# Layer 1 of the last block of a DLRM tower: two of its four chunks by halves of 128 samples

## Chip, cores, metric

One core of one Trainium2 chip runs the kernel. The metric is the device time in microseconds of a whole execution; a median of several executions is given. A profile is one execution, with times from its own first instruction.

## What is computed

A recommendation tower over 2048 samples. Each sample has 26 categorical fields (rows of 128 numbers out of 26 tables) and one dense vector of 128 numbers. All pairwise dot products of these 27 vectors (351) and the dense vector make 479 features, which go through three layers:

```python
e = jnp.stack([tbl_0[ids[:, 0]], ..., tbl_25[ids[:, 25]]], axis=1)
T = jnp.concatenate([dense[:, None, :], embs], axis=1)
Z = jnp.einsum('bnd,bmd->bnm', T, T)
iu0, iu1 = jnp.triu_indices(27, k=1)
z = Z[:, iu0, iu1]
h = jnp.concatenate([z, r_dense], axis=1)
h = jnp.maximum(h @ W_top1 + b_top1, 0.0)   # 479 -> 512
h = jnp.maximum(h @ W_top2 + b_top2, 0.0)   # 512 -> 256
y = h @ W_top3                              # 256 -> 1
```

## The kernel before

The samples go in NB = 8 blocks of BS = 256, each block in TB = 2 halves of 128 samples. Per block:

- Nine fields come from small tables by one-hot products (`onehots`, L391), the other 17 by gathers of GpSimd (L356), which TensorE transposes (`transposes`, L378). ACT and DVE write them into `fieldsT`.
- `grams` (L405) makes the pairwise products in NG = 8 tiles, m = 0 to 7; tiles 0 to 3 belong to the first half, 4 to 7 to the second. ACT and DVE evict each tile (`gram_out`, L562 and L723) by quads; in the second half of the last block two quads each, into `rows` instead of `gram`.
- `move_pairs` (L262) brings the pairs of a half into `pairs` by nine DMAs. It waits until all tiles of that half are evicted. In the last block the nine are shared out over SyncE, GpSimd and ACT (`LAST_SP`, `LAST_POOL`, `LAST_ACT`): first half 5, 4 and 0, second half 3, 4 and 2.
- Layer 1 works on fp32r operands split into a high and a low part: `pairs_high` (ACT, L548) rounds, `pairs_low` (DVE, L701) subtracts. In the last block both are called per half, h = 0 and h = 1, in two instructions each (`PARTS`).
- `layer1_products` (L422 to L424) makes for one chunk c of 128 of the 512 outputs three products per tile of features (high by high, high by low, low by high). There are three tiles of pairs and one of dense features, so 12 products of 256 columns for a chunk, 9 of them with pairs.
- `layer2` (L456, f32) has C2 = 2 outputs and C1 = 4 chunks of input; each f32 product shows as two instructions. ACT evicts (`layer2_out`, L580), DVE applies the weights of layer 3 (`weighted_h2`, L707, L710), TensorE sums over partitions (`layer3`, L464), ACT evicts (L586), SyncE stores (L312).

The layers of a block run during the next block. Behind the last block they stand open. There each chunk of layer 1 has a PSUM bank of its own (`last_ps`): chunks 0 and 1 in the banks of the transposes, 2 and 3 in those of gram buffer 0. Each engine runs its list in program order. Behind the last gram tile the lists are:

- TensorE: dense products of chunks 0 and 1, layer 2 of block 6, dense products of chunks 2 and 3, layer 3 of block 6, a wait for both low parts, 36 products with pairs (`last_layer1`), layer 2, layer 3.
- ACT: two DMA issues of the second half, `pairs_high(7, 0)`, `layer2_out(6)`, `layer3_out(6)`, `pairs_high(7, 1)`, the four evictions of layer 1 (`last_layer1_out`, L566), and the outputs of layers 2 and 3.
- DVE: `weighted_h2(6)`, `pairs_low(7, 0)`, `pairs_low(7, 1)`, `weighted_h2(7)`.

## Time and profile before

| | |
|---|---|
| median of 3 runs | 398.52 us |
| lowest, highest | 397.36, 399.92 us |
| profiled execution | 399.12 us |
| its span, first to last instruction | 397.3 us |
| mean granted clock of TensorE | 0.983 |
| busy shares of PE, DVE, ACT, POOL | 93%, 59%, 45%, 71% |

The difference between the profiled execution and its span is what lies around the instructions. A busy share is an average over the whole span; the change touches only what stands behind the last gram tiles, so the views that matter are those of the last 30 us: the chain of work that ended last, the timeline of each engine there, the transfers, and the granted clock by stretch (1.00 is 2.4 GHz, 0.50 is 1.2 GHz).

### The profile page before, as it was taken

Reading aid. Unit: us, or ns where it says so; the run is one execution under the profiler, and the core shown is the slowest. Engines: PE = TensorE matmul, PEld = TensorE weight load, DVE = VectorE, ACT = ScalarE, POOL = GpSimd, SP = SyncE. Lnnn points to the kernel's source line nnn. Section 1 sums busy time; section 2 is a strip of 40 time slices with the busy share of each in tenths; the row PEclk is TensorE's granted clock in tenths of the full one; section 3 lists DMA queues with packets and bytes.
Section 4 is the critical chain, followed back from the end, with each engine's and each line's share of the span. In section 5 each row is a group of like instructions: output and inputs, shape, how many; then the busy total and the mean of one; then the engine's idle time right before and its main releaser. Section 6 shows DMA issues by size and latency. Waiting matters only on the chain.

```text
span 397.3 us, 7852 instructions
## 1 busy us (share of the span) xinstructions
PE 367.8 (93%) x2976; PEld 353.8 (89%) x2976; DVE 234.7 (59%) x502; ACT 178.3 (45%) x388; POOL 283.7 (71%) x287
## 2 busy tenths in 40 slices
PE   0867897899999999999999999999999999999976
PEld 0867687899999999999999999999999999999965
DVE  4999932786348671878348671868348671832420
ACT  3551434544364363644364363544364363644432
POOL 6787777877777777877777777877777777873320
PEclk9998969999999999999999999999999999999989
DMA  7876223252224423252224323252224323221110
GB/s 264 317 256 226 60 60 103 65 183 54 72 69 115 139 59 83 56 193 55 72 60 123 133 58 83 57 192 54 72 61 125 131 59 82 56 58 35 22 20 1
DMA packets 22530, 39.55 MB, mean 100 GB/s; under 512 B 6954, under 2 KB 14415, under 8 KB 22494
## 3 DMA queue, kind: packets, MB, share of 16 engines
q0 software_dynamic: 9184, 18.00, 17.2%
q1 hardware_dynamic: 13170, 21.00, 16.1%
q8 instruction: 24, 0.39, 0.4%
q14 instruction: 12, 0.10, 0.1%
q10 hardware_dynamic: 140, 0.07, 0.1%
HBM read 35.94 MB, written 0.01 MB: 90 GB/s over the span
## 4 chain that ended last, share of the span: by engine, by line
PE 67%; POOL 15%; issue 7%; ACT 5%; DMA 4%; SPq 1%; DVE 0%; ACTq 0%; POOLq 0%
PE layer L391 26%; PE gram_ps L405 21%; POOL rows L356 15%; PE layer L456 5%; PE turned L378 4%; PE layer L422 3%; PE layer L424 3%; PE layer L423 3%; DMA h<-in_tables 2%; ACT fieldsT L532 2%; ACT gram L562 1%; DMA pairs<-rows 1%; ACT fieldsT L525 1%; PE layer L464 1%; DMA rows<-in_table,gather_ids 1%
## 5 line engine op out<-in xcount | busy, mean ns | idle before, releaser
L356 POOL DMA_INDIRECT rows<-in_table,gather_ids x272 | 277.1, 1019 | 84.1 <-issue 81.7
L391 PE MATMUL layer<-onehot,table_hi 128*128 128x256 f32 x576 | 142.1, 288 | 17.3 <-DVE table_lo L728 9.8
L391 PE MATMUL layer<-onehot,table_lo 128*128 128x256 f32 x576 | 139.8, 284 | 0.0
L391 PEld LDWEIGHTS layer<-onehot,table_hi 128*128 128x128 f32 x576 | 110.4, 192 | 20.2 <-issue 17.8
L405 PE MATMUL gram_ps<-fieldsT 128*122 128x104 f32 x1024 | 120.7, 273 | 1.3 <-issue 1.2
L405 PEld LDWEIGHTS gram_ps<-fieldsT 128*122 128x122 f32 x1024 | 116.7, 191 | 5.3 <-issue 4.4
L391 PEld LDWEIGHTS layer<-onehot,table_lo 128*128 128x128 f32 x576 | 110.5, 192 | 0.0
L562 ACT ACTIVATE gram<-gram_ps 26x208 f32<-26x208 f32 x180 | 60.7, 337 | 62.2 <-PE gram_ps L405 37.9
L670 DVE TENSOR_SCALAR onehot<-ids_all,row_number 128x512 fp32r<-128x512 int32 (+1 forms) x208 | 79.9, 445 | 9.7 <-issue 5.7
L664 DVE TENSOR_SCALAR onehot<-ids_all,row_number 128x513 fp32r<-128x513 int32 x112 | 74.9, 734 | 10.4 <-DMA ids_all<-in_ids_t 10.4
L532 ACT ACTIVATE fieldsT<-layer 128x256 f32<-128x256 f32 x72 | 45.4, 636 | 65.9 <-PE layer L391 58.4
L723 DVE COPY gram<-gram_ps 26x208 f32<-26x208 f32 x60 | 20.5, 357 | 75.0 <-PE gram_ps L405 43.9
L378 PE MATMUL turned<-ident,rows 128*128 128x128 f32 x272 | 42.9, 277 | 5.4 <-DMA rows<-in_table,gather_ids 5.2
L378 PEld LDWEIGHTS turned<-ident,rows 128*128 128x128 f32 x272 | 32.6, 145 | 7.5 <-DMA rows<-in_table,gather_ids 6.8
L680 DVE COPY fieldsT<-turned 128x512 f32<-128x512 f32 (+1 forms) x40 | 25.9, 647 | 19.8 <-PE turned L378 18.8
L456 PE MATMUL layer<-h,w_sb 128*128 128x256 f32 x128 | 28.9, 379 | 0.0
L525 ACT ACTIVATE fieldsT<-turned 128x512 f32<-128x512 f32 (+1 forms) x40 | 27.3, 684 | 3.1 <-PE turned L378 2.3
L456 PEld LDWEIGHTS layer<-h,w_sb 128*128 128x128 f32 x128 | 23.7, 190 | 2.9
L571 ACT ACTIVATE h<-layer,b_sb 128x256 f32<-128x256 f32 x28 | 13.3, 476 | 25.5 <-PE layer L424 25.5
L422 PE MATMUL layer<-pairs_hi,w_hi 126*128 126x256 f32 (+1 forms) x84 | 23.7, 282 | 0.0
L424 PE MATMUL layer<-pairs_hi,w_lo 126*128 126x256 f32 (+1 forms) x84 | 23.7, 282 | 0.0
L423 PE MATMUL layer<-pairs,w_hi 126*128 126x256 f32 (+1 forms) x84 | 23.5, 280 | 0.0
(67 smaller groups left out, 204.9 us busy)
## 6 DMA issues: line engine op xcount, KB each, us to landing
ids_all<-in_ids_t SPq DMA_DIRECT2D x8, 778.5 KB
rows<-in_table,gather_ids POOLq DMA_INDIRECT x272, 2.7
ids_all<-in_ids_t SPq DMA_DIRECT2D x8, 519.0 KB
gram<-in_tables SPq DMA_DIRECT2D x7, 512.0 KB, 5.5
h<-in_tables SPq DMA_DIRECT2D x2, 512.0 KB, 7.4
denseT<-in_dense SPq DMA_DIRECT2D x8, 128.0 KB
h<-in_w SPq DMA_DIRECT2D x4, 256.0 KB, 3.5
pairs<-gram SPq DMA_DIRECT2D x15, 39.0 KB
```

What stands on the lines that cost most here:

```text
L356: eng.indirect_dma_start(rows[:, h, f, :], None, gather_tables[f], bass.IndirectOffsetOnAxis(ap=gather_ids[:, n * TB + h, f:f + 1], axis=0))\
L378: mm = eng.transpose(turned_ps[t % 2][:, at:at + P], rows[:, h, f, :], ident[:, :])
L391: mm = eng.matmul(bank(use)[:, 0:BS], part[:, f, half * HC + c, :], onehot[:, u % RING, half * HC + c, f % UNIT * BS:(f % UNIT + 1) * BS], ...
L405: mm = eng.matmul(gram_ps[m % 2][0:GM, g, 0:QUADS * NI], left, right, start=True, stop=True)
L422: eng.matmul(ps, w_hi, hi, start=(first and k == tiles[0]), stop=False)
L423: eng.matmul(ps, w_hi, lo, start=False, stop=False)
L424: mm = eng.matmul(ps, w_lo, hi, start=False, stop=(last and k == tiles[-1]))
L456: mm = eng.matmul(bank(use)[:, 0:BS], w2_sb[:, k, c * P:(c + 1) * P], h1[:, k, :], start=(k == 0), stop=(k == C1 - 1))
L532: eng.activation(fieldsT[:, :, :, NI - f].rearrange("p (h g) q -> p h q g", g=GR), layer_ps[k % 2][:, 0:BS].rearrange("p (h q g) -> p h q ...
L562: eng.activation(to, of, ACT.Copy).then_inc(gram_out_act, 1)
L664: mm = eng.tensor_scalar(onehot[:, u % RING, c, 0:ROWS_OF * row] .rearrange("p (r s) -> p r s", s=row), indices[:, :, 0:row], row_number[: ...
L670: eng.tensor_scalar(onehot[:, u % RING, c, 0:size], ids_all[:, j * PAIR:j * PAIR + size], row_number[:, c:c + 1], None, ALU.is_equal)
```

## The change

In the last block, chunks 0 and 1 (`BY_TILES` = 2) of layer 1 are made by halves of 128 samples, chunks 2 and 3 as before for all 256.

- TensorE: the dense products of chunks 0 and 1 ahead of layer 2 of block 6 are made for the first half only. Behind layer 3 of block 6 it waits for the first half's low parts and makes the 18 products with pairs of chunks 0 and 1 for that half. Then, for each of the two chunks, it waits until ACT has evicted the first half and makes the three dense products of the second half (they start a new accumulation in the same bank). Then it waits for the second half's low parts, and makes chunks 2 and 3 whole, then chunks 0 and 1 for the second half.
- `last_layer2` takes the chunks in the order of their eviction (2, 3, 0, 1), the first three for both outputs, then the last for both.
- ACT evicts six pieces instead of four (`LAST_OUT`): chunks 0 and 1 first half, 2, 3, chunks 0 and 1 second half. `pairs_high(7, 0)` moves from behind ACT's DMA issues to between its evictions of gram tiles 6 and 7.
- DVE: `pairs_low(7, 0)` moves from behind `weighted_h2(6)` to between its evictions of gram tiles 6 and 7.

```diff
--- before.py
+++ after.py
@@ -266,6 +266,10 @@
         LAST_SP = (MOVES[0::2], [MOVES[0], MOVES[3], MOVES[8]])
         LAST_POOL = (MOVES[1::2], MOVES[4:8])
         LAST_ACT = ([], MOVES[1:3])
+
+        BY_TILES = 2
+        LAST_OUT = [(c, 0) for c in range(BY_TILES)] + [(c, None) for c in range(BY_TILES, C1)]
+        LAST_OUT += [(c, 1) for c in range(BY_TILES)]
         assert all(len(LAST_SP[h]) + len(LAST_POOL[h]) + len(LAST_ACT[h]) == len(MOVES) for h in range(TB))
         PARTS = [(K1[0], slice(0, TRIO - 1)), (K1[TRIO - 1], slice(TRIO - 1, TRIO))]
 
@@ -413,11 +417,12 @@
                     eng.wait_ge(bank_out, NUMBER["onehot", n, ONEHOTS[n] - 1] + 1)
                     eng.wait_ge(dense_in_fields, n + 1)
 
-            def layer1_products(n, c, tiles, first, last):
-                ps = last_ps[c] if last_block(n) else bank(("layer1", n, c))[:, 0:BS]
+            def layer1_products(n, c, tiles, first, last, h=None):
+                ps = last_ps[c][:, samples(h)] if last_block(n) else bank(("layer1", n, c))[:, 0:BS]
                 for k in tiles:
                     m = K1[k]
-                    hi, lo = (dense_hi[:, :], dense_lo[:, :]) if k == TRIO else (pairs_hi[0:m, k, :], pairs[0:m, k, :])
+                    hi, lo = (dense_hi, dense_lo) if k == TRIO else (pairs_hi[0:m, k, :], pairs[0:m, k, :])
+                    hi, lo = hi[:, samples(h)], lo[:, samples(h)]
                     w_hi, w_lo = w1_hi[0:m, k, c * P:(c + 1) * P], w1_lo[0:m, k, c * P:(c + 1) * P]
                     eng.matmul(ps, w_hi, hi, start=(first and k == tiles[0]), stop=False)
                     eng.matmul(ps, w_hi, lo, start=False, stop=False)
@@ -433,29 +438,40 @@
                         eng.wait_ge(dense_split, n + 1)
                     layer1_products(n, c, range(TRIO + 1), True, True)
 
-            def last_layer1_dense(chunks):
+            def last_layer1_dense(chunks, h=None):
                 for c in chunks:
-                    layer1_products(NB - 1, c, [TRIO], True, False)
-
-            def last_layer1():
-                eng.wait_ge(pairs_lo_made, len(PARTS) * (NB + 1))
-                for c in range(C1):
-                    layer1_products(NB - 1, c, range(TRIO), False, True)
+                    layer1_products(NB - 1, c, [TRIO], True, False, h)
+
+            def last_layer1(chunks, h=None):
+                for c in chunks:
+                    layer1_products(NB - 1, c, range(TRIO), False, True, h)
 
             def layer2(n):
-                if not last_block(n):
-                    eng.wait_ge(bank_out, NUMBER["layer1", n, C1 - 2] + 1)
+                eng.wait_ge(bank_out, NUMBER["layer1", n, C1 - 2] + 1)
                 for c in range(C2):
                     use = ("layer2", n, c)
                     wait_bank(use)
                     for k in range(C1):
-                        if c == 0 and last_block(n):
-                            eng.wait_ge(last_out, k + 1)
-                        elif c == 0 and k == C1 - 1:
+                        if c == 0 and k == C1 - 1:
                             eng.wait_ge(bank_out, NUMBER["layer1", n, C1 - 1] + 1)
                         mm = eng.matmul(bank(use)[:, 0:BS], w2_sb[:, k, c * P:(c + 1) * P], h1[:, k, :],
                                         start=(k == 0), stop=(k == C1 - 1))
                     mm.then_inc(bank_made, 1)
+
+            def last_layer2():
+                order = [LAST_OUT.index((c, None if c >= BY_TILES else TB - 1)) for c in range(C1)]
+                ks = sorted(range(C1), key=lambda c: order[c])
+                for c in range(C2):
+                    wait_bank(("layer2", NB - 1, c))
+                for some in (ks[:-1], ks[-1:]):
+                    for c in range(C2):
+                        for k in some:
+                            if c == 0:
+                                eng.wait_ge(last_out, order[k] + 1)
+                            mm = eng.matmul(bank(("layer2", NB - 1, c))[:, 0:BS], w2_sb[:, k, c * P:(c + 1) * P],
+                                            h1[:, k, :], start=(k == ks[0]), stop=(k == ks[-1]))
+                        if ks[-1] in some:
+                            mm.then_inc(bank_made, 1)
 
             def layer3(n):
                 use = ("layer3", n, 0)
@@ -505,13 +521,20 @@
                         onehots(n + 1, f)
                 grams(n, range(EARLY_AT, NG))
             eng.wait_ge(dense_split, NB)
-            last_layer1_dense(range(2))
+            last_layer1_dense(range(BY_TILES), 0)
             layer2(NB - 2)
             gram_waits(eng, NB - 1, NG - 1)
-            last_layer1_dense(range(2, C1))
+            last_layer1_dense(range(BY_TILES, C1))
             layer3(NB - 2)
-            last_layer1()
-            layer2(NB - 1)
+            eng.wait_ge(pairs_lo_made, len(PARTS) * NB)
+            last_layer1(range(BY_TILES), 0)
+            for c in range(BY_TILES):
+                eng.wait_ge(last_out, c + 1)
+                last_layer1_dense([c], 1)
+            eng.wait_ge(pairs_lo_made, len(PARTS) * (NB + 1))
+            last_layer1(range(BY_TILES, C1))
+            last_layer1(range(BY_TILES), 1)
+            last_layer2()
             layer3(NB - 1)
 
         @block.scalar
@@ -561,9 +584,11 @@
                     to, of = quad_out(n, q, m)
                     eng.activation(to, of, ACT.Copy).then_inc(gram_out_act, 1)
 
-            def last_layer1_out(c):
-                eng.wait_ge(last_made, c + 1)
-                eng.activation(h1[:, c, :], last_ps[c], ACT.Relu, bias=b1_sb[:, c:c + 1]).then_inc(last_out, 1)
+            def last_layer1_out(k):
+                c, h = LAST_OUT[k]
+                eng.wait_ge(last_made, k + 1)
+                eng.activation(h1[:, c, samples(h)], last_ps[c][:, samples(h)], ACT.Relu, bias=b1_sb[:, c:c + 1])\
+                   .then_inc(last_out, 1)
 
             def layer1_out(n, c):
                 k = NUMBER["layer1", n, c]
@@ -634,13 +659,14 @@
                     if m == NG - 1 and n < NB - 1:
                         onehots_out(n + 1, 0)
                     gram_out(n, m)
+                    if m == EARLY_AT and last_block(n):
+                        pairs_high(n, 0)
             move_pairs(eng, NB - 1, 1, LAST_ACT[1], pairs_moved_act)
-            pairs_high(NB - 1, 0)
             layer2_out(NB - 2)
             layer3_out(NB - 2)
             pairs_high(NB - 1, 1)
-            for c in range(C1):
-                last_layer1_out(c)
+            for k in range(len(LAST_OUT)):
+                last_layer1_out(k)
             layer2_out(NB - 1)
             layer3_out(NB - 1)
 
@@ -783,8 +809,9 @@
                         fields_out(n + 1, 0, g)
                 for m in range(EARLY_AT, NG):
                     gram_out(n, m)
+                    if m == EARLY_AT and last_block(n):
+                        pairs_low(n, 0)
             weighted_h2(NB - 2)
-            pairs_low(NB - 1, 0)
             pairs_low(NB - 1, 1)
             weighted_h2(NB - 1)
 
```

## Rows read from the trace of the kernel before

**Rows 1.** The page: its span, and TensorE's granted clock in 40 slices.

```profile
span 397.3 us, 7852 instructions
...
PEclk9998969999999999999999999999999999999989
```

**Rows 2.** The chain that ended last, from 366 us on: start us, us, what.

```profile
377.08 0.88 SPq L262
...
378.74 4.23 DMA pairs<-rows
383.00 0.42 ACT pairs_hi L548
383.45 0.64 DVE pairs L701 x2
384.13 0.39 PE turned L422
384.51 0.12 PE turned L423
...
386.00 0.21 PE turned L424
...
390.17 3.47 PE layer L456 x16
```

**Rows 3.** Timeline of ACT: start us, us, engine, line, instruction, [idle before <-releaser].

```profile
374.55 0.70 ACT L562 ACTIVATE rows<-gram_ps 26x208 f32<-26x208 f32 x2 [1.01 <-PE gram_ps L405]
376.25 0.71 ACT L562 ACTIVATE rows<-gram_ps 26x208 f32<-26x208 f32 x2 [1.01 <-PE gram_ps L405]
377.10 2.13 ACTq L262 DMA_DIRECT2D pairs<-rows  x2
379.36 0.62 ACT L548 ACTIVATE pairs_hi<-pairs 126x256 fp32r<-126x256 f32 x2 [2.40 <-PE layer L456]
380.00 0.91 ACT L580 ACTIVATE h<-layer,b_sb 128x256 f32<-128x256 f32 x2
```

**Rows 4.** Timeline of DVE, the evictions of gram tiles 6 and 7.

```profile
374.55 0.76 DVE L723 COPY rows<-gram_ps 26x208 f32<-26x208 f32 x2 [0.95 <-PE gram_ps L405]
376.25 0.76 DVE L723 COPY rows<-gram_ps 26x208 f32<-26x208 f32 x2 [0.95 <-PE gram_ps L405]
```

**Rows 5.** Tile pairs, GpSimd's first-half moves; issues of 372 to 374.6 (KB, us to landing).

```profile
L262 POOL DMA_DIRECT2D pairs<-gram x4: 580/848/1307, 370.1 to 373.1; - x4
...
pairs<-gram POOLq DMA_DIRECT2D x1, 7.5 KB, 3.6
```

**Rows 6.** Windows: width, busy us (instructions) by engine, PEclk, DMA share, GB/s.

```profile
376.00:376.10 0.10, 0.10 (x4) 0.10 (x3) 0.00 (x0) 0.00 (x0) 0.00 (x0) 1.00 0.02 5
...
382.20:382.40 0.20, 0.00 (x0) 0.00 (x0) 0.00 (x0) 0.17 (x1) 0.00 (x0) 1.00 0.06 15
382.40:383.00 0.60, 0.00 (x0) 0.00 (x0) 0.00 (x0) 0.20 (x2) 0.00 (x0) 1.00 0.00 0
```

**Rows 7.** Windows of TensorE's hole and of the stretch at the low clock.

```profile
380.90:384.10 3.20, 0.80 (x4) 0.12 (x2) 1.65 (x5) 0.99 (x4) 0.00 (x0) 1.00 0.04 10
...
385.20:388.60 3.40, 3.40 (x19) 3.40 (x18) 0.00 (x0) 0.95 (x2) 0.00 (x0) 0.50 0.00 0
```

**Rows 8.** The chain again, transposes and grams ahead of the end.

```profile
366.26 0.44 PE turned L378 x4
...
369.17 7.06 PE gram_ps L405 x64
```

**Rows 9.** Timeline of TensorE: the last dense product and layer 3 of block 6.

```profile
380.82 0.28 PE L424 MATMUL gram_ps<-dense_hi,w_lo 128*128 128x256 f32 x1
381.60 0.59 PE L464 MATMUL layer<-h,ones 128*1 128x256 f32 x2 [0.50 <-DVE h L710]
```

**Rows 10.** Groups by form, ACT, 375 to 390 us: busy us, mean ns | idle before.

```profile
L566 ACT ACTIVATE h<-turned,b_sb 128x256 f32<-128x256 f32 x2 | 1.0, 476 | 3.4 <-PE turned L424 3.4
...
L548 ACT ACTIVATE pairs_hi<-pairs 124x128 fp32r<-124x128 f32 x2 | 0.6, 292 | 0.0
```

## Prediction

> **What bounds the kernel now.** I read the page first: TensorE is busy nearly all of the span, at the full clock in all slices but a few [rows 1]. Seven eighths of the kernel are untouched by the change, so everything happens behind the last gram tile. There I read the chain that ended last [rows 2]. The reader should see that TensorE is not the bound between 377 and 384: the last evictions of the gram release the moves of the second half's pairs (377.08), their last transfer lands 5.9 us later, ACT makes the high part at 383.00, DVE the low part at 383.45, and only then do the 36 products of layer 1 start (384.13). They take 390.17 - 384.13 = 6.0 us with the first of layer 2 behind them, and layer 2, its evictions, layer 3 and the store follow in series. Then the timelines of ACT and DVE between 374 and 381 [rows 3, 4]: both are in-order queues, and the change puts new waits there. Last the windows of transfers and of the clock [rows 6, 7].
>
> Two facts of the old order matter. The products of layer 1 stand 0.12 us apart up to 385.2 and 0.21 us apart up to 388.6 [rows 2]: the granted clock is 0.50 in that stretch (1.2 GHz instead of 2.4), after 3.2 us in which TensorE was busy only 0.80 us [rows 7]. At 0.12 us each the 36 would take 4.3 us; the first starts at 384.13 and layer 2 at about 390.0 (its chain row, 390.17, is one product late), so the low clock costs 5.9 - 4.3 = 1.6 us. And layer 2 did not wait for its last chunk: it started as soon as layer 1's last product was through.
>
> **The change, part by part.**
>
> *The early high and low parts (the expensive part).* pairs_high(7, 0) now stands in ACT's queue ahead of the eviction of gram tile 7, and pairs_low(7, 0) likewise in DVE's. Before, ACT was done with tile 6 at 374.55 + 0.70 = 375.25 and idled up to tile 7 at 376.25; the first half's high part came at 379.36, behind the transfers that ACT issues [rows 3]. Are the first half's pairs there at 375.25? No. Nine moves bring them; GpSimd issues its last at 373.1 and it lands 3.6 us later, at 376.7 [rows 5]. SyncE's last lands about then too: the last traffic of these moves ends at 376.1, and for the second half the traffic ended at 382.4 while ACT was released at 383.0, 0.6 later [rows 6], which gives 376.7 again. If the last packet counted it would be 376.1; that is the lower bound. So ACT stands from 375.25 to 376.7, then makes the high part in 0.61 us (as in [rows 3] for its two tiles), and starts tile 7 at 377.33 instead of 376.25. DVE gets the low part 0.45 us behind the start of the high part [rows 2] (377.15), needs 0.62 for both tiles, and starts tile 7's two quads at 377.8 instead of 376.25; they take 0.76 [rows 4] and end at 378.55 instead of 377.01. Queued behind them are all moves of the second half, on SyncE, ACT and GpSimd: they wait for all evictions. They start **1.54 us later**, at 378.62, and with the same 5.9 us land at 384.5. By the lower bound of the landing it is 0.95 late.
>
> The Trainium skill, "TensorE: Matmul & The Clock Gate" (Part 1, the paragraph "Engine queue depths"), says that ACT and DVE are strict FIFOs; that speaks against this edit, and the trace agrees as far as ACT's 379.36 came only behind its own two issues.
>
> *The work that the stall pushes back on TensorE.* ACT's two issues take 2.13 us [rows 3] and now end at 380.8; layer 2's outputs of block 6 follow there instead of at 380.00, and layer 3 of block 6, 1.6 us behind them [rows 3, 9], starts at 382.4 instead of 381.6 and ends at 383.0. This is hidden: the second half lands at 384.5.
>
> *Chunks 0 and 1, first half.* 18 products of 128 columns. None stands in the trace in this type. The nearest rows: grams with 104 moving columns stand 7.06 / 64 = 0.110 us apart and transposes with 128 columns 0.44 / 4 = 0.11 [rows 8], against 0.12 for 256 columns [rows 2]. Fewer columns did not make those cheaper, so I take 0.11. Bounds: 0.06 (half of 0.12, if cost follows columns) and 0.22 (an f32 product of 256 columns is two instructions of 3.47 / 16 = 0.217, so half of the columns, 0.22, if the short form falls back to that). At 0.11 they run from 383.0 to 385.0, under the wait for the second half, and cost nothing; up to 0.14 they stay hidden, as ACT's first eviction can't end before 385.5.
>
> By the Trainium skill, the same page, section "LDWEIGHTS (loading the stationary operand)", a weight load goes by its weight columns, 128 / 1.2 = 107 ns whatever moves past it; halving the moving columns then saves nothing. The sum by it would be 0.1 us less than mine; by half price for half columns, 1.1 us less.
>
> *Behind the second half.* ACT's high part: 384.55 to 385.16; DVE's low part ends at 385.62, and the old order would start products at 385.68. The new one has ACT evict chunk 0's first half first: 128x128, which I put at 0.35, between 0.29 (124x128 in SBUF) and 0.48 (128x256 out of PSUM) [rows 10]. It ends at 385.52, TensorE does 3 dense products to 385.91; the second eviction ends at 385.88 and 3 more end at 386.27. So this costs **+0.6 us**. Then 18 products of 256 columns, 2.14 (at 0.119), and 18 of 128, 1.98, where 36 x 0.119 = 4.28 stood: **-0.16**. Layer 1 ends at 390.4.
>
> *Layer 2 by arrival.* Same 16 instructions, 3.47 us. As nothing waited before, nothing is gained; since both outputs now finish together, DVE's multiply moves under the second eviction and ACT's second eviction starts up to 0.05 later: **+0.05**. 24 products more are issued in all; those past the arrival are in the terms above.
>
> *The clock.* TensorE's hole of 380.9 to 384.1 with 0.8 us of work is now split: idle 380.9 to 382.4, busy to 385.0, idle to 385.6, busy from there. I take it that the clock then holds: **-1.6**. If it falls as before, 0.
>
> Sum: 1.54 + 0.6 - 0.16 + 0.05 = +2.03 at equal clock; -1.6 gives **+0.4**. The profiled execution took 399.12 us in all (1.8 around its span), so **399.5 us**. The median is 398.52, 0.6 lower; I don't take the 0.6 off, since the profiled time less its clock loss is 397.5, where the fastest run lies (397.36), and the forecast rests on that base.
>
> **Rivals.**
>
> 1. *The stall, and the clock falls anyway* (22%). For it: the products of the filled hole have half the columns, and 1.5 us of idleness stay. Against: TensorE works half of the hole. 399.1 + 2.0 = 401.1.
> 2. *The half-wide products cost 0.22 us* (12%), the slower side. For it: no fp32r product under 256 columns stands in the trace, and f32 costs that. Against: the grams' 0.110. The first half's 18 would then end at 383.0 + 3.96 = 387.0, the 6 dense at 388.3, the 18 wide at 390.4, the last 18 at 394.4, against 390.4: +4.0, so 403.5. In general the end is 385.1 + 42 p; it is slower by over 1% (402.5) from p = 0.20.
> 3. *The half-wide products cost 0.06* (12%). The last 18 give 0.9, the dense ones 0.17: 399.5 - 1.1 = 398.4.
> 4. *No stall* (10%): the first half has landed by 375.2, or so nearly that the idle second of ACT and DVE covers it. For it: most of its traffic is over by then. Against: [rows 5, 6]. It takes 1.54 off: 398.0. This is the change as meant, and still only 1.1 under the profiled execution, all of it from the clock.
> 5. The forecast has 38%; 6% are left for what I don't see.
>
> **How the numbers follow.** Range: 397.3 to 402.0. It holds cases 1, 3, 4 and the forecast, with the scatter of the runs of before (397.36 to 399.92) on the lowest case; case 2 and the rest, 18%, are left out. A difference of 1%, 4 us, is about what a measurement of this kernel can tell from no change. Faster by over that (under 394.5) no case gives: 3%. Slower: case 2 and a slow tail of case 1, 16%. Within: 81%.
>
> **What would show it.** ACT's high part of the first half between tiles 6 and 7, at 376.7 and released by a transfer; DVE's tile 7 ending at 378.5; SyncE's first move of the second half at 378.6; the last landing at 384.5; products of 128 columns 0.11 apart; TensorE's wide products starting at 386.3; granted clock 1.00 from 383 on. I am wrong if the high part runs at 375.3 (case 4), if half-wide products stand 0.06 or 0.2 apart (3, 2), or if the clock column shows 0.50 behind 384 (1).

## The result

The changed kernel took 402.46 us in the median of 7 executions (400.28 to 403.37), the kernel before 398.52 of 7 in the same comparison: ratio 1.0092 (95% interval 1.0066 to 1.0117), slower by 0.9%. The forecast was 399.5 with a range up to 402.0: the time lies above the range. Two more comparisons of the same pair gave 400.82 against 398.74, ratio 1.0048 (1.0013 to 1.0083), and 402.06 against 399.17, ratio 1.0053 (1.0026 to 1.0080). So the kernel is slower, by 0.5 to 0.9%, and its median moves between comparisons. Why it moves is the main finding. (One execution of the second comparison, of 405.71 us, fell in the chip's slower state; the median of 400.82 holds it, the ratios and the groups below do not.)

The profiled execution is the fastest of the first seven: 400.28 us with a span of 398.5. In it nearly every step stands where the forecast put it. Timeline of ACT in the changed kernel, against [rows 3]; this execution runs 0.44 us later than the one before from the grams on (374.99 against 374.55 for tile 6):

```profile
374.99 0.70 ACT L585 ACTIVATE rows<-gram_ps 26x208 f32<-26x208 f32 x2 [1.01 <-PE gram_ps L409]
377.28 0.62 ACT L571 ACTIVATE pairs_hi<-pairs 126x256 fp32r<-126x256 f32 x2 [1.59 <-DMA pairs<-gram]
377.92 0.70 ACT L585 ACTIVATE rows<-gram_ps 26x208 f32<-26x208 f32 x2
379.23 2.14 ACTq L262 DMA_DIRECT2D pairs<-rows  x2
381.48 0.84 ACT L605 ACTIVATE h<-layer,b_sb 128x256 f32<-128x256 f32 x2 [2.86 <-PE layer L457]
...
385.23 0.62 ACT L571 ACTIVATE pairs_hi<-pairs 126x256 fp32r<-126x256 f32 x2 [1.15 <-DMA pairs<-rows]
385.75 0.61 ACT L590 ACTIVATE h<-turned,b_sb 128x128 f32<-128x128 f32 x2
```

ACT idles 1.59 us for the first half's transfers between tiles 6 and 7. DVE follows, against [rows 4]:

```profile
374.99 0.76 DVE L749 COPY rows<-gram_ps 26x208 f32<-26x208 f32 x2 [0.95 <-PE gram_ps L409]
377.73 0.63 DVE L727 TENSOR_TENSOR pairs<-pairs,pairs_hi 126x256 fp32r<-126x256 f32 x2 [1.98 <-ACT pairs_hi L571]
378.39 0.76 DVE L749 COPY rows<-gram_ps 26x208 f32<-26x208 f32 x2
```

And the chain that ended last, against [rows 2]:

```profile
379.22 0.89 SPq L262
...
380.86 4.34 DMA pairs<-rows
385.23 0.62 ACT pairs_hi L571 x2
385.84 0.26 ACT h L590
386.15 0.33 PE turned L427
386.48 0.11 PE turned L428
...
387.03 0.17 PE gram_ps L427
387.20 0.12 PE gram_ps L428
...
389.40 0.11 PE turned L429
...
391.19 3.09 PE layer L471 x14
```

Less the 0.44: SyncE's first move of the second half stands at 378.78, 1.70 later than before (forecast 1.54); the landing at 384.8 (384.5); the first wide product at 386.4 by the timeline of TensorE and 386.6 by the chain (386.3); layer 2 at 390.6 (390.4). The half-wide products are 0.11 us apart (0.11), the wide ones 0.12. TensorE's granted clock, against [rows 7], stays at 2.4 GHz; the windows are the hole ahead of layer 3, the first half's products, and the rest up to layer 2:

```profile
381.40:383.10 1.70, 0.14 (x3) 0.05 (x2) 0.84 (x2) 0.84 (x2) 0.62 (x2) 1.00 0.33 68
383.10:385.70 2.60, 2.60 (x20) 2.14 (x20) 0.03 (x1) 0.85 (x3) 0.00 (x0) 1.00 0.04 11
385.70:391.00 5.30, 4.97 (x44) 4.85 (x43) 0.60 (x2) 1.97 (x6) 0.00 (x0) 1.00 0.00 0
```

This execution is not the typical one, and that is where the forecast failed.

### The profile page after: what moved, and what is told of

It reads as the page before. It is cut to its first block, busy times and chain, and to the rows that moved or that the text cites. A ratio compares the mean times of both kernels' runs of the same rounds, so it can differ in the third digit from the quotient of the medians.

```text
span 398.5 us, 7902 instructions
## 1 busy us (share of the span) xinstructions
PE 368.4 (92%) x3000; PEld 354.1 (89%) x3000; DVE 234.5 (59%) x502; ACT 178.2 (45%) x390; POOL 284.3 (71%) x287
## 4 chain that ended last, share of the span: by engine, by line
PE 67%; POOL 15%; issue 6%; ACT 5%; DMA 4%; SPq 2%; DVE 1%; ACTq 0%; DVEq 0%; POOLq 0%
PE layer L395 28%; PE gram_ps L409 19%; POOL rows L360 15%; PE layer L457 4%; PE turned L382 4%; PE layer L427 3%; PE layer L429 3%; PE layer L428 3%; ACT fieldsT L555 2%; ACT gram L585 2%; DMA gram<-in_tables 1%; SPq L262 1%; DMA pairs<-rows 1%; ACT fieldsT L548 1%; PE layer L480 1%
## 5 line engine op out<-in xcount | busy, mean ns | idle before, releaser
L395 PE MATMUL layer<-onehot,table_hi 128*128 128x256 f32 x576 | 144.5, 291 | 15.5 <-DVE table_lo L754 9.9
L395 PE MATMUL layer<-onehot,table_lo 128*128 128x256 f32 x576 | 142.0, 287 | 0.0
L395 PEld LDWEIGHTS layer<-onehot,table_hi 128*128 128x128 f32 x576 | 112.3, 195 | 18.4 <-issue 14.6
L409 PE MATMUL gram_ps<-fieldsT 128*122 128x104 f32 x1024 | 117.8, 269 | 1.7 <-issue 1.4
L409 PEld LDWEIGHTS gram_ps<-fieldsT 128*122 128x122 f32 x1024 | 114.0, 187 | 5.3 <-issue 4.4
L395 PEld LDWEIGHTS layer<-onehot,table_lo 128*128 128x128 f32 x576 | 112.3, 195 | 0.0
L706 DVE COPY fieldsT<-turned 128x512 f32<-128x512 f32 (+1 forms) x40 | 25.9, 646 | 20.7 <-PE turned L382 19.6
L457 PE MATMUL layer<-h,w_sb 128*128 128x256 f32 x112 | 25.4, 380 | 0.0
L428 PE MATMUL layer<-pairs,w_hi 126*128 126x256 f32 (+1 forms) x84 | 23.5, 280 | 0.0
L457 PEld LDWEIGHTS layer<-h,w_sb 128*128 128x128 f32 x112 | 20.7, 190 | 2.5
```

The lines of the kernel that those rows point to most:

```text
L395: mm = eng.matmul(bank(use)[:, 0:BS], part[:, f, half * HC + c, :], onehot[:, u % RING, half * HC + c, f % UNIT * BS:(f % UNIT + 1) * BS], ...
L409: mm = eng.matmul(gram_ps[m % 2][0:GM, g, 0:QUADS * NI], left, right, start=True, stop=True)
L428: eng.matmul(ps, w_hi, lo, start=False, stop=False)
L457: mm = eng.matmul(bank(use)[:, 0:BS], w2_sb[:, k, c * P:(c + 1) * P], h1[:, k, :], start=(k == 0), stop=(k == C1 - 1))
```

## The experiments

The results give the mean granted clock of each execution. It counts low stretches anywhere in the execution, so only a profile says where they lie: executions of the kernel before with a mean of 0.983 took anything from 396.9 to 402.3 us. Each run below has 11 or 12 executions of its own and was compared with the kernel before on the same chip; ratios are to the kernel before. Two chips were used. The changed kernel filled, the half-wide filler, the first run with banks apart and layer 2 by arrival ran on one, where the changed kernel itself was not run; all others ran on the other. The kernel before has about the same median on both (398.83, and 398.74 and 399.17).

### The changed kernel twice more

No edit.

> The changed kernel once more, to see in a second profile what its typical execution does and the profiled one did not. Theory A (the clock): the executions near the median differ from the profiled one (400.28 us) only in how many stretches TensorE spends at 1.2 GHz; time goes with the granted clock, about 0.7 us for each 0.0043 of mean clock, and a slow stretch shows either in the last 25 us or in the first 75. Theory B (the stall varies): the landing of the first half's moves comes later than 377.3 in the typical execution, so that ACT's high part starts at 378 or later, at any clock.

Measured: 400.82 us, 399.21 and more. The second profile is one of 402.44 us. Its ACT idles 1.74 us for the transfer where the first idled 1.59, and the high part starts at 376.77, not at 378 or later, so theory B fails. What differs is the clock. Chain of that profile:

```profile
383.64 0.11 PE turned L427
...
384.17 0.21 PE turned L428
...
386.73 0.21 PE turned L428
...
389.26 0.21 PE gram_ps L427
...
391.02 0.12 PE gram_ps L427
```

Windows of the same profile, from the hole to layer 2:

```profile
380.80:382.60 1.80, 0.09 (x2) 0.07 (x2) 0.84 (x2) 0.84 (x2) 0.71 (x2) 1.00 0.35 69
382.60:383.80 1.20, 1.20 (x8) 0.76 (x9) 0.00 (x0) 0.37 (x1) 0.00 (x0) 1.00 0.07 20
383.80:387.20 3.40, 3.40 (x18) 3.39 (x18) 0.63 (x2) 1.24 (x4) 0.00 (x0) 0.51 0.01 2
387.20:390.70 3.50, 3.50 (x17) 3.50 (x18) 0.00 (x0) 0.47 (x1) 0.00 (x0) 0.50 0.00 0
390.70:394.00 3.30, 3.30 (x28) 3.22 (x27) 0.00 (x0) 1.21 (x3) 0.00 (x0) 1.00 0.00 0
```

TensorE is at 1.2 GHz for 6.9 us (383.8 to 390.7) where the kernel before had it for 3.4 [rows 7], though it was busy all through the first half of that. From SyncE's first move of the second half (378.72, 379.22) to the chain's entry of layer 2 (393.34, 391.19) this profile takes 14.62 us and the first 11.97: 2.65 us more for the same work.

> The changed kernel a third time, for the share of its executions in the slow group (401.5 us and more, where one or two stretches at 1.2 GHz fall into the last 20 us). So far 6 of 7 and 5 of 12. Theory A: again two groups, 399 to 401 and 402 to 405, the median anywhere between 400.3 and 402.5 by their share; a profile of the slow group shows clock 0.50 behind 383, one of the fast group 1.00. If the median were a property of the kernel alone: 401.6 in one group.

Measured: 402.06 us (399.46 to 403.38), profile at 401.6 us of span with the same picture: clock 0.50 from 384.8 to 391.6, in both halves of that stretch, with TensorE busy for 3.40 us of each 3.40. Over the three comparisons 30 executions fall into two groups without overlap: 13 of 399.2 to 401.1 us (median 400.3), all with a mean clock of 0.981 or more, and 17 of 401.9 to 404.5 us (median 402.8), all with 0.979 or less. The shares were 1 of 7, 7 of 11 and 5 of 12, so the median falls into one group or the other. Of theory A, the two groups hold, and the profiles put the low stretches at the end; its rate of 0.7 us for each 0.0043 of mean clock does not hold inside a group (399.21 us at 0.981, 400.56 at 0.991). ACT idled 1.59 us for the transfer in the profile that kept the clock, and 1.74 and 1.85 in the two that lost it. Whether that 0.2 us decides it can't be told from three profiles.

### The places back

Against the changed kernel.

```diff
-                    if m == EARLY_AT and last_block(n):
-                        pairs_high(n, 0)
...
+            pairs_high(NB - 1, 0)
...
-                    if m == EARLY_AT and last_block(n):
-                        pairs_low(n, 0)
...
+            pairs_low(NB - 1, 0)
```

> The changed kernel with the first half's high and low parts back at their old places (ACT behind its two DMA issues, DVE behind the weighting of block 6); the tiles and the order of layer 2 stay. Theory A (the stall of ACT and DVE costs 1.5 us): 1.5 us faster than the changed kernel, so 400.9 in the median, second half's moves issued 2.1 us behind the end of the grams as in the kernel before... that is 1.1 us behind the start of tile 7's evictions. Theory C (the early places are paid for by the first half's products being hidden): no faster, since the first half's products then end later.

Measured: 399.47 us, ratio 1.0008 (0.9981 to 1.0036), in the same comparison as the 400.82 and 1.0048: 1.35 us by medians, 1.6 by ratios (the 400.9 expected was worked out from the median of 402.46). The second half's moves follow the evictions of tile 7 at once (ACT's issues at 376.60, tile 7 at 375.75), and SyncE's first stands 2.54 us behind the start of tile 6, against 4.23, 4.38 and 4.49 in the three profiles of the changed kernel. No execution is above 400.8, where 4 of 11 of the changed kernel, beside it on the same chip, were above 401.9. So the difference of the medians holds two things, the stall and the clock. Between two profiles that both kept the clock, what lies behind the start of tile 6 is 22.25 us here and 23.5 in the changed kernel, 1.3 us less, though the moves are 1.7 earlier: the first half's products now end at 383.7, and with the second eviction behind them the first wide product starts at 384.69. That is part of theory C. Without the stall, halves in the same banks bring nothing that can be measured.

### Only the early places

Against the kernel before.

```diff
+                    if m == EARLY_AT and last_block(n):
+                        pairs_high(n, 0)
...
-            pairs_high(NB - 1, 0)
...
+                    if m == EARLY_AT and last_block(n):
+                        pairs_low(n, 0)
...
-            pairs_low(NB - 1, 0)
```

> The kernel before with only the first half's high and low parts moved ahead of gram tile 7's evictions. Theory A: 1.5 us slower than the kernel before, second half's first move 1.5 us later, the last landing still 5.9 us behind it. If the wait were free: same as before. TensorE's hole is 1.5 us longer and empty here, so the low clock should stay in most executions and add nothing new or up to 0.2.

Measured: 401.62 us (400.57 and more), ratio 1.0073 (1.0043 to 1.0103): 2.9 us by medians, about twice the expected. The windows of its profile, from the hole on, name the rest:

```profile
380.00:384.70 4.70, 1.05 (x6) 0.36 (x5) 0.84 (x2) 1.58 (x5) 1.11 (x2) 1.00 0.21 40
384.70:388.10 3.40, 2.64 (x12) 2.64 (x13) 0.63 (x2) 0.56 (x3) 0.00 (x0) 0.50 0.00 0
388.10:391.50 3.40, 3.40 (x18) 3.40 (x17) 0.00 (x0) 0.63 (x2) 0.00 (x0) 0.50 0.00 0
391.50:395.00 3.50, 3.50 (x22) 3.21 (x22) 0.00 (x0) 1.42 (x3) 0.00 (x0) 0.99 0.00 0
```

The longer hole brought two stretches at 0.50 instead of one. Layer 1 took 392.69 - 385.46 = 7.2 us in the chain instead of 6.0. So the stall of the other engines is paid twice here: once as itself, once by a longer low stretch of TensorE's clock. The next run, in which TensorE has work in the hole, is the test that it is the idleness that lengthens it. That is the point that the expectation, and the forecast, missed ("add nothing new or up to 0.2").

### The early places without the clock

```diff
+
+            def filler(count):
+                gram_waits(eng, NB - 1, NG)
+                for k in range(count):
+                    eng.matmul(gram_ps[1][:, 0:2, :].rearrange("p g c -> p (g c)"), w1_hi[:, TRIO, 0:P], dense_hi[:, :], start=True, stop=True)
...
+            filler(12)
...
+            filler(14)
```

(Shown against the run above.)

> The kernel before with only the early places of the first half's high and low parts, and extra products of 256 columns in TensorE's holes (12 ahead of layer 3 of block 6, 14 behind; extra work into a bank that nobody reads, nothing left out). It takes the clock out of the price of the stall: with only the early places the kernel was 2.9 us slower (401.62), layer 1 taking 7.2 us at 1.2 GHz. By the terms: the stall alone is 1.5, and the filled kernel before was 398.54 and 397.55, so 399.6 here. If the stall's price were the whole 2.9: 401.2.

Measured: 399.29 us, ratio 1.0016 (0.9992 to 1.0039). In its profile the clock is 1.00 and layer 1 is at 0.12 us a product; windows of the filled hole and of layer 1:

```profile
380.00:385.30 5.30, 4.15 (x31) 3.34 (x29) 1.47 (x4) 1.83 (x5) 1.02 (x2) 1.00 0.17 34
385.30:390.00 4.70, 4.68 (x38) 4.65 (x39) 0.00 (x0) 1.50 (x4) 0.00 (x0) 1.00 0.00 0
```

It is 2.3 us under the same kernel unfilled. Against the kernel before with its own hole filled (next run) it is 0.75 us more by medians and 1.8 by ratios (1.0016 against 0.997), so the stall by itself is 1 to 2 us, and about half of the 2.9 is the clock. The profiles, which both kept the clock, say 1.9 to 2.0 us for the stall (the table further down: 23.3 us behind tile 6 against 21.3 and 21.4).

### The hole of the kernel before, filled

Against the kernel before.

```diff
+
+            def filler(count):
+                gram_waits(eng, NB - 1, NG)
+                for k in range(count):
+                    eng.matmul(gram_ps[1][:, 0:2, :].rearrange("p g c -> p (g c)"), w1_hi[:, TRIO, 0:P], dense_hi[:, :], start=True, stop=True)
...
+            filler(14)
```

> The kernel before with 14 extra products (256 columns, 1.7 us in all, into a PSUM bank that nobody reads) between layer 3 of block 6 and the wait for the second half's low parts: extra work, no work left out. It measures the price of the clock alone. If the clock falls because TensorE idles in that hole: granted clock 1.00 from 384 on and 1.0 to 1.6 us faster than the kernel before, 397.2 in the median. If the fall has another cause: same time, clock 0.50 behind 385 as before.

Measured: 398.54 us, ratio 0.997 (0.9938 to 1.0002). In the profile the clock is 1.00 from 383.5 to 391.0 and layer 1 takes 391.01 - 386.46 = 4.6 us in the chain, against 6.0 before [rows 2]. By the profile the price of the clock is 1.4 us, as read. The median of 397.2 was missed: by the medians the gain is only 0.2, by the ratio 1.2, with an interval that touches no change. Two things that the profiles show stand in its way. This profile took 399.99 us although it kept the clock, since its ACT started tile 6 at 376.85, 2.3 us later than before: executions differ by as much ahead of the end, for reasons that no run here isolates. And the kernel before does not fall to 1.2 GHz at the end in every execution: the last run below has its program up to layer 2, and kept 2.4 GHz in its profile.

### The same with half-wide filler

```diff
-                    eng.matmul(gram_ps[1][:, 0:2, :].rearrange("p g c -> p (g c)"), w1_hi[:, TRIO, 0:P], dense_hi[:, :], start=True, stop=True)
+                    eng.matmul(gram_ps[1][:, 0, :], w1_hi[:, TRIO, 0:P], dense_hi[:, 0:P], start=True, stop=True)
```

(Shown against the run above.)

> As the run that put 14 extra products of 256 columns into the kernel before (398.54 us, clock 1.00 to the end), but of 128 columns each. They stand 0.11 us apart, so the engine is busy by the profile nearly as long. Theory A1 (half-wide products count for the clock as much as wide ones): same time and clock as that run. Theory A2 (they count for less): the clock falls in this run behind the wait as in the kernel before, and the median is 0.5 to 1.5 us above that run.

Measured: 397.55 us, ratio 1.0001 (0.9976 to 1.0026), clock 1.00 at the end of its profile. Seven executions lie between 396.9 and 397.8, five between 399.1 and 400.7 and these with the lower mean clocks (0.979 to 0.981 as against 0.983 to 0.995). The median is 1.0 below the run with wide filler, the ratio 0.3% above: inconclusive. Whether a half-wide product counts for less with the clock is left open.

### The changed kernel, filled

Against the changed kernel.

```diff
+
+            def filler(count):
+                gram_waits(eng, NB - 1, NG)
+                for k in range(count):
+                    eng.matmul(gram_ps[1][:, 0:2, :].rearrange("p g c -> p (g c)"), w1_hi[:, TRIO, 0:P], dense_hi[:, :], start=True, stop=True)
...
+            filler(12)
```

> The changed kernel with 12 extra products of 256 columns (1.4 us, into a PSUM bank that nobody reads; extra work, nothing left out) ahead of layer 3 of block 6, in the first of its two holes. The second profile of the changed kernel fell to 1.2 GHz from 383.9 to 390.7 and took 2.6 us longer from the second half's moves to the end of layer 1 than the first one, which kept 2.4 GHz. Theory A (what the forecast missed is the clock, which falls because TensorE does too little from 381 on): the extra work holds the clock in most executions, the slow group (402 us and more) goes, median 1 us or more under the changed kernel's. Theory B (the clock falls for what the half-wide products are, or at random): same median and same spread as the changed kernel.

Measured: 400.01 us (399.11 to 400.63), ratio 1.0037 (1.0020 to 1.0053). All 12 executions lie where the faster 13 of 30 of the changed kernel lie; the group above 401.9, which held 17 of 30, is gone. So the group is the clock's, and work in TensorE's hole ahead of layer 3 of block 6 takes it away. One rival is left open: this run was on the other chip than the 17 of 30, and the changed kernel has no executions there. On one chip, the filler in the kernel with the early places (above) says the same: its profile kept the clock, and 10 of its 12 executions are faster than every one of the unfilled kernel's. The 1.2 us that remain over the kernel before are the stall and the dense products, less what the clock gives back.

### The second halves in banks of their own

Against the changed kernel.

```diff
+        second_ps = [gram_ps[1][:, g, :] for g in (0, GT // 2)]
...
-                ps = last_ps[c][:, samples(h)] if last_block(n) else bank(("layer1", n, c))[:, 0:BS]
+                ps = second_ps[c] if h == 1 else last_ps[c][:, samples(h)] if last_block(n) else bank(("layer1", n, c))[:, 0:BS]
...
+            gram_waits(eng, NB - 1, NG)
+            last_layer1_dense(range(BY_TILES), 1)
...
-            for c in range(BY_TILES):
-                eng.wait_ge(last_out, c + 1)
-                last_layer1_dense([c], 1)
...
-                eng.activation(h1[:, c, samples(h)], last_ps[c][:, samples(h)], ACT.Relu, bias=b1_sb[:, c:c + 1])\
+                eng.activation(h1[:, c, samples(h)], second_ps[c] if h == 1 else last_ps[c][:, samples(h)], ACT.Relu, bias=b1_sb[:, c:c + 1])\
...
-                    if m == EARLY_AT and last_block(n):
-                        pairs_high(n, 0)
...
+            pairs_high(NB - 1, 0)
...
-                    if m == EARLY_AT and last_block(n):
-                        pairs_low(n, 0)
...
+            pairs_low(NB - 1, 0)
```

> The changed kernel with both of its costs taken away: the first half's high and low parts at their old places, and the second half of chunks 0 and 1 in PSUM banks of their own (gram buffer 1, free once tile 7 is evicted), so that its six dense products come ahead of layer 3 of block 6 and wait for no eviction of the first half. By the terms of the forecast: stall 0, dense products behind the arrival 0, products 4.1 us instead of 4.3, layer 2 +0.05, and TensorE works through most of its hole, so the clock mostly holds: 397.5 in the median, 1.2 under the kernel before and 2 under the run with the places back. If the clock does not care: 398.6.

Measured: 397.42 us (397.01 to 399.11), ratio 0.9978 (0.9957 to 1.0000). Windows of its profile, from the dense products on to layer 2: TensorE has no hole left.

```profile
380.20:383.80 3.60, 3.60 (x31) 3.09 (x30) 1.89 (x6) 1.61 (x5) 0.00 (x0) 1.00 0.07 17
383.80:388.30 4.50, 4.50 (x40) 4.45 (x40) 0.12 (x1) 1.68 (x4) 0.00 (x0) 1.00 0.00 0
```

> The version with the places back and the second halves in banks of their own once more, head to head with the kernel before: 397.4 in the median, 1.0 to 1.4 us under the kernel before.

Measured: 397.18 us (396.61 to 398.36) against 399.17, ratio 0.9962 (0.9939 to 0.9985). This version beats both kernels: 24 executions, none above 399.2. Its gain is the clock's and not the split's: behind the start of tile 6 its two profiles take 21.4 and 21.3 us, and kernels with chunks made whole took 21.4 and 21.3 where they kept the clock (the table below). Timeline of ACT in the first of its profiles, around the arrival:

```profile
382.84 0.62 ACT L571 ACTIVATE pairs_hi<-pairs 126x256 fp32r<-126x256 f32 x2 [0.53 <-DMA pairs<-rows]
383.36 0.35 ACT L590 ACTIVATE h<-turned,b_sb 128x128 f32<-128x128 f32 x1
384.10 0.37 ACT L590 ACTIVATE h<-turned,b_sb 128x128 f32<-128x128 f32 x1 [0.39 <-PE turned L430]
```

The first wide product starts at 383.97 here, 1.1 us behind the start of ACT's high part, as in the kernel before (384.13 behind 383.00); the evictions of the first half lie beside the products instead of ahead of them.

### Banks apart, early places kept

Against the run above; ACT's and DVE's early places are those of the changed kernel again.

```diff
+                    if m == EARLY_AT and last_block(n):
+                        pairs_high(n, 0)
...
-            pairs_high(NB - 1, 0)
...
+                    if m == EARLY_AT and last_block(n):
+                        pairs_low(n, 0)
...
-            pairs_low(NB - 1, 0)
```

> The changed kernel with its early places, but with the second half of chunks 0 and 1 in PSUM banks of their own, so that the six dense products of the second half come ahead of layer 3 of block 6. Against the version with both undone (397.42) it has the stall alone: 1.5 more, 398.9, if the clock holds as well; against the changed kernel it saves the 0.6 of evictions and dense products, and 0.7 us of work more stand in TensorE's hole, so fewer executions in the slow group: 398.9 to 399.5.

Measured: 401.85 us, ratio 1.0057 (1.0021 to 1.0094). Five of 11 executions lie between 398.8 and 400.1, six between 401.9 and 404.0. The lower group is where the terms put it (398.9). The other half of the expectation missed: six half-wide products more in the hole did not make the low clock rarer, where twelve wide ones ahead of layer 3 had removed it. How much work, and of which width, is enough is open. The mean clock of an execution does not sort these cleanly: 401.85 us has 0.983, and 398.88 has 0.982.

### Layer 2 by arrival alone

Against the kernel before.

```diff
+
+            def last_layer2():
+                for c in range(C2):
+                    wait_bank(("layer2", NB - 1, c))
+                for some in (range(C1 - 1), range(C1 - 1, C1)):
+                    for c in range(C2):
+                        for k in some:
+                            if c == 0:
+                                eng.wait_ge(last_out, k + 1)
+                            mm = eng.matmul(bank(("layer2", NB - 1, c))[:, 0:BS], w2_sb[:, k, c * P:(c + 1) * P],
+                                            h1[:, k, :], start=(k == 0), stop=(k == C1 - 1))
+                        if C1 - 1 in some:
+                            mm.then_inc(bank_made, 1)
...
-            layer2(NB - 1)
+            last_layer2()
```

> The kernel before with layer 2 of the last block in two stages: chunks 0 to 2 for both outputs, then chunk 3 for both. Forecast: nothing waited for the last chunk, so no gain, and both outputs end together, so up to 0.1 us slower: same within the interval, DVE's multiply now under ACT's second eviction. If an output's eviction was on the path before (two evictions of 0.48 apart by 1.7 us), it could gain nothing either; a gain of over 0.5 us would refute the reading.

Measured: 398.43 us, ratio 0.9994 (0.9970 to 1.0018): no difference. In its profile layer 2 starts at 387.64 and layer 3 at 392.52, 4.88 us later. Before it was 4.8 (390.01 to 394.81). Both outputs are evicted one behind the other at the end:

```profile
390.93 0.84 ACT L593 ACTIVATE h<-layer,b_sb 128x256 f32<-128x256 f32 x2 [2.61 <-PE layer L468]
```

This run says more than it was made for. Up to layer 2 TensorE's program is that of the kernel before, and so is the hole: 0.50 us idle ahead of layer 3 of block 6 and 2.02 behind it, against 0.50 and 1.93. There the clock fell; here the products stand 0.12 us apart up to layer 2. Its chain, against [rows 2]:

```profile
383.25 0.39 PE turned L422
383.63 0.12 PE turned L423
...
385.78 0.12 PE gram_ps L423
...
387.69 0.12 PE gram_ps L424
387.81 3.04 PE layer L468 x14
```

Layer 1 takes 4.4 us by the timeline (383.25 to 387.64), against 5.9 before (384.13 to 390.01). So the hole of the kernel before is one in which the clock falls in some executions and holds in others, as in the changed kernel.

### The profiles side by side

In the table the stretch behind tile 6 is the span less the start of ACT's eviction of gram tile 6; all that the change touches lies in it, and what varies ahead of it is out.

| profile | tile 6 at | span | behind tile 6 | low clock at the end |
|---|---|---|---|---|
| kernel before | 374.55 | 397.3 | 22.8 | 3.4 |
| layer 2 by arrival | 373.57 | 395.0 | 21.4 | none |
| hole of the kernel before, filled | 376.85 | 398.1 | 21.3 | none |
| the same, half-wide filler | 374.10 | 395.5 | 21.4 | none |
| only the early places | 373.89 | 399.8 | 25.9 | 6.8 |
| early places, filled | 373.73 | 397.0 | 23.3 | none |
| changed kernel, first | 374.99 | 398.5 | 23.5 | none |
| changed kernel, second | 374.34 | 400.6 | 26.3 | 6.9 |
| changed kernel, third | 375.18 | 401.6 | 26.4 | 6.8 |
| changed kernel, filled | 373.78 | 397.4 | 23.6 | none |
| places back | 374.05 | 396.3 | 22.3 | none |
| banks apart, first and second | 374.24, 374.12 | 395.6, 395.4 | 21.4, 21.3 | none |
| banks apart, early places | 374.21 | 397.2 | 23.0 | none |

## Why the prediction was wrong

**The sum at equal clock: right.** Behind tile 6, with the clock kept, the kernel before needs 21.4 us (by the run with layer 2 by arrival) and the changed one 23.5: +2.1 for the forecast's +2.03.

**The stall: right.** The first half's high part waited for its transfer in front of tile 7, as forecast, at 376.84 in the old time for 376.7, and moved the second half by 1.70 us for 1.54; over six profiles with the early places SyncE's first move stands 1.7 to 2.0 us later, counted from tile 6. Putting the places back took off 1.3 us between profiles that kept the clock, and 1.35 to 1.6 by medians and ratios, which hold some of the clock's price too.

**Half-wide products: right.** 0.11 us apart as the grams' rows said, so neither rival 2 (0.22) nor rival 3 (0.06).

**Evictions and dense products behind the arrival: right.** The first wide product stands at 386.4 to 386.6 for 386.3. In banks of their own this cost is gone.

**Layer 2: nearly.** +0.08 alone and 4.94 for 4.80 in the changed kernel, where I had +0.05.

**The clock: wrong.** The step that failed reads "I take it that the clock then holds: -1.6", with the chance of the opposite put at 22% and its price at 1.6. 17 of 30 executions lie in the group whose two profiles fell to 1.2 GHz at the end, 2.5 us above the other by the medians (2.8 behind tile 6, between profiles). The price in the kernel before was mis-sized a little too: 1.5 us in layer 1 and 1.3 in all, where the sum took off 1.6. Three readings went wrong in this step. First, the hole was not filled but moved: the stall in ACT widened TensorE's idle time ahead of layer 3 of block 6 from 0.50 us [rows 9] to 1.56 in the first profile and 1.71 and 1.82 in the two that fell, and so left it without work (0.09 us in 1.80 in the second) just ahead of the first half's products. The forecast had priced this shift as hidden, since nothing waited for it; it was hidden in the chain and not in the clock. Second, one low stretch of 3.4 us stood in the trace before, and I took its length as the price; the changed kernel had 6.8 to 6.9 us in both low profiles. Third, the products that I counted on to hold the clock ran in the low stretch themselves, 0.21 us apart, up to 386.3 in the second profile, past ACT's first eviction (385.2 to 385.5), so that the dense and wide products behind them started late too. The low case is 402.8 by measurement where rival 1 had 401.1, and it holds most executions; the forecast's own case measured 400.3 for 399.5. The range ended between the two.

What speaks for idleness as the cause, beyond the coincidence: extra work ahead of layer 3 removed the group (12 of 12 executions, on the other chip); taking the stall away removed it beside the changed kernel on the same chip (places back, 12 of 12); more idleness in the kernel before (only the early places) doubled the low stretch in its profile, and work in that hole took the stretch away. So idleness makes the fall likelier and longer, but does not settle it: the kernel before and the run with layer 2 by arrival had the same hole, and one fell. What stays open is why some executions of the same program keep the clock, and how products of different width count. It was luck that the profile first taken was the one of seven in the lower group, in which every other term could be read at the full clock.

## What to carry to other kernels

A wait placed ahead of a drain that others need is paid in all that the engine's idle time does not cover: compare the landing time of its data, to the tenth, with the idle time ahead of the next eviction, before moving it. When TensorE's gaps change, price the clock as two cases with their own times, the low one perhaps longer than the stretch that the old trace shows, from several executions and not from one profile, and count every shift of small work that opens a gap as a shift on the path. Where a split opens a wait on an eviction for the bank's sake, a second bank takes it away: that, with the old places, made this change 0.2 to 0.4% faster than the kernel before, where it had been 0.5 to 0.9% slower. And take the clock out of a gain before crediting it to the overlap: at the full clock the halves brought nothing here (21.4 us behind tile 6 with and without them), and the gain lay in a TensorE without a hole.

## What the runs showed of the hardware

Halving the moving columns of an fp32r product from 256 to 128 saved 0.01 us at 2.4 GHz (0.12 to 0.11) and nothing at 1.2 GHz (0.21 both). The Trainium skill, "TensorE: Matmul & The Clock Gate", section "LDWEIGHTS (loading the stationary operand)", prices a weight load by its weight columns alone, P / 1.2 ns for P of them; for 128 that gives an estimate of 107 ns. The 0.11 us agrees with it, and at half the clock the spacing is 0.21. That the weight load is what sets the spacing was not tested: no run changed the weight columns. The low clock lasted 3.4 us in one profile and 6.8 to 6.9 in three others, of kernels with the early places; in two of them it went on for another 3.4 us after 3.4 in which TensorE was busy all the time by its records.
